# Raw score rows stored with no gap, and loaded four batches at a time

### Which function is being tuned?

```
matrix_bd = q_v @ p^T                             # raw scores, T x (2T-1)
matrix_bd = rel_shift(matrix_bd)[:, :, :, :T] * scale
scores = (q_u @ k^T) * scale + matrix_bd
attn = softmax(scores)
out = attn @ v
```

### What was edited?

The pitch of a row in `scratch_scores` becomes 272, which is what is stored of a row, so rows follow each other without a gap, and a group begins where the group before it ends. The four batch elements of a query that a load takes are then one run of 3 x 272 + 252 = 1068 columns, 4272 bytes, in HBM and in `bd`, which gets rows of 272 columns instead of 252. The load's inner pattern is this single run in place of four runs of 252 columns (1008 bytes). VectorE reads 252 of the 272 columns.

```diff
         self.STORED = 272
-        self.PITCH = 288
+        self.PITCH = 272
...
-        assert (self.WROWS - 1) * self.PITCH + self.STORED <= self.group_step()
+        assert self.STORED <= self.PITCH
 
     def group_step(self):
-        return self.WROWS * self.PITCH - self.WIN
+        return self.WROWS * self.PITCH
...
-        bd = sb("bd", [s.TT, BUFFERS, s.B, s.T])
+        bd = sb("bd", [s.TT, BUFFERS, s.B, s.PITCH])
...
-                sp.dma_start(bd[:, half % BUFFERS, first:end, :],
-                             dram(scratch, head * scratch.shape[1] + s.TT * a * query + s.WIN - 1 + first * s.PITCH,
-                                  [[query, s.TT], [s.PITCH, s.B // 2], [1, s.T]]))\
+                run = (s.B // 2 - 1) * s.PITCH + s.T
+                sp.dma_start(bd[:, half % BUFFERS, first:end, :].rearrange("p b t -> p (b t)")[:, 0:run],
+                             dram(scratch, head * scratch.shape[1] + HALF * a * s.group_step() + s.WIN - 1 + first * s.PITCH,
+                                  [[s.group_step(), HALF], [query, s.WIN], [1, run]]))\
                   .then_inc(bd_loaded[half % BUFFERS][part], 16)
...
-                                                   bd[:, half % BUFFERS, b, :], scale=-1.0, scalar=3.0e38,
+                                                   bd[:, half % BUFFERS, b, 0:s.T], scale=-1.0, scalar=3.0e38,
```

### What does the profiler show before the change?

How to read it: one execution, slowest core, us unless ns; L and a number is a source line. 1 busy time by engine, 2 the same in 40 slices (tenths; PEclk the granted TensorE clock), 3 DMA queues, 4 the chain that set the end, 5 groups by cost and what they waited for, 6 DMA issues and landing times.

```text
span 345.5 us, 5611 instructions; the slowest of 8 cores (337.3 to 345.5 us)
## 1 busy us (share of the span) xinstructions
PE 303.5 (88%) x1763; PEld 232.0 (67%) x1763; DVE 214.4 (62%) x581; ACT 161.6 (47%) x463; POOL 148.5 (43%) x108
## 2 busy tenths in 40 slices
PE   1699999999999998487988999989879899999960
PEld 1588787788888886343865677656657667767750
DVE  0496998485363003578352687777768788876543
ACT  3305460403030002667264687767768677544633
POOL 1367405485960000430912764448445945434300
PEclk9999999999999999569555599999999999999995
DMA  7974023513011000003998999998999999871004
GB/s 156 238 190 151 0 67 125 190 46 146 2 53 39 4 0 3 1 0 91 250 255 220 250 284 290 267 296 258 296 297 288 290 294 271 253 224 57 1 2 120
DMA packets 44619, 54.10 MB, mean 157 GB/s; under 512 B 4247, under 2 KB 42486, under 8 KB 43182
## 3 DMA queue, kind: packets, MB, share of 16 engines
q1 hardware_dynamic: 44590, 53.74, 54.2%
HBM read 27.76 MB, written 18.86 MB: 135 GB/s over the span
## 4 chain that ended last, share of the span: by engine, by line
DMA 28%; PE 17%; ACT 5%; DVE 5%; SPq 2%; issue 2%; ACTq 0%; DVEq 0%
DMA scratch_scores<-raw_sb 21%; DMA bd<-scratch_scores 6%; PE o_p L1147 6%; PE e_p L1129 3%; PE o_p L1116 2%; PE s_p L1102 2%; SPq L1002 1%; ACT parts L795 1%; ACT e_sb L1206 1%; PE raw_p L1166 1%; PE raw_p L1159 1%; ACT h_sb L1232 1%; DMA q_stack<-parts 1%; DVE x_neg L1259 1%; PE h_p L738 1%
## 5 line engine op out<-in xcount | busy, mean ns | idle before, releaser
L1069 POOL TENSOR_TENSOR e_sb<-e_sb,inverse 128x504 f32<-128x504 f32 x64 | 65.8, 1028 | 73.5 <-DVE inverse L1248 72.1
L375 PE MATMUL gram_p<-x_parts 128*128 128x512 f32 x336 | 83.2, 356 | 0.0
L1206 ACT ACTIVATE e_sb<-x_neg,neg_max 128x252 f32<-128x252 f32 x128 | 63.5, 498 | 38.6 <-DVE neg_max L1259 35.3
L1147 PE MATMUL o_p<-e_t,v_sb 128*32 128x128 f32 x512 | 69.7, 281 | 8.6 <-DVE y L1273 4.6
L375 PEld LDWEIGHTS gram_p<-x_parts 128*128 128x128 f32 x336 | 62.9, 188 | 10.9 <-issue 0.9
L1147 PEld LDWEIGHTS o_p<-e_t,v_sb 128*32 128x32 f32 x512 | 52.1, 112 | 20.8 <-issue 15.5
L1259 DVE CUSTOM_DVE_ANT_0 x_neg<-s_p,bd 128x252 f32<-128x252 f32 x128 | 48.2, 414 | 24.5 <-DMA bd<-scratch_scores 17.6
L316 POOL TENSOR_TENSOR x_raw<-x_raw,m_rows 128x3200 f32<-128x3200 f32 (+2 forms) x6 | 43.4, 7232 | 44.8 <-DMA x_raw<-in_x_rest 34.1
L1129 PE MATMUL e_p<-ident,e_sb 128*128 128x128 f32 x256 | 44.2, 298 | 0.0
L378 PE MATMUL gram_p<-x_parts 128*128 128x512 f32 x112 | 44.2, 395 | 0.0
L1199 ACT ACTIVATE raw_sb<-raw_p 128x272 f32<-128x272 f32 x112 | 37.6, 384 | 11.7 <-PE raw_p L1087 11.5
(11 more groups left out here) (173 smaller groups left out, 326.4 us busy)
## 6 DMA issues: line engine op xcount, KB each, us to landing
scratch_scores<-raw_sb SPq DMA_DIRECT2D x32, 544.0 KB, 7.8
bd<-scratch_scores SPq DMA_DIRECT2D x32, 504.0 KB, 5.9
x_raw<-in_x_rest SPq DMA_DIRECT2D x4, 1600.0 KB, 8.1
q_stack<-parts SPq DMA_DIRECT2D x24, 128.0 KB, 6.7
k_stack<-parts SPq DMA_DIRECT2D x24, 128.0 KB, 6.6
x_raw<-in_x_rest SPq DMA_DIRECT2D x1, 1536.0 KB, 10.7
x_in<-in_x_own SPq DMA_DIRECT2D x2, 512.0 KB, 8.9
x_raw<-in_x_rest SPq DMA_DIRECT2D x1, 768.0 KB, 7.7
```

The source lines that it names most:

```text
L375: nc.tensor.matmul(gram_p[bank][:, 0:2 * lags * s.D], high, data[:, t + lag:t + lag + lags, :, :].rearrange("p t a c -> p (t a c)"), start ...
L1069: nc.gpsimd.tensor_tensor(data, data, inverse[:, n % E_SLOTS, :].unsqueeze(2).to_broadcast([s.TT, 2, s.T]), ALU.mult).then_inc(normed, 1)
L1147: last = nc.tensor.matmul(o_p[rows, place:place + s.TT], v_sb[:, b, j, head // 2, cols], e_t[:, n % 2, c:c + s.TT], start=(j == 0), stop=( ...
L1206: nc.scalar.activation(e_sb[:, n % E_SLOTS, a, 0:s.T], x_neg[:, n % 2, a, :], ACT.Exp, scale=-1.0, bias=neg_max[:, n % 2, a:a + 1], accum_ ...
```

### How fast was the old version?

| what | value |
| --- | --- |
| time, median of 3 runs (lowest, highest) | 345.47 us (344.57, 347.5) |
| the profiled execution's own time | 347.44 us |
| its span on the slowest core (core 1) | 345.5 us |
| TensorE (matmul) busy | 303.5 us, 88% of the span |
| VectorE / ScalarE / GpSimd busy | 214.4 / 161.6 / 148.5 us |
| DMA packets, bytes | 44619, 54.10 MB |
| chain that ended last: DMA / TensorE / ScalarE / VectorE | 28% / 17% / 5% / 5% of the span |
| of it the stores `scratch_scores<-raw_sb` | 21% |
| of it the loads `bd<-scratch_scores` | 6% |
| stores: 32 of 544 KB, median from issue to landing | 7.8 us |
| loads: 32 of 504 KB, median from issue to landing | 5.9 us |

### Did it help?

The kernel now needs 17.7% more time.

The changed kernel takes 407.28 us (median of 6 runs, 404.97 to 410.18) against 345.62 us of the kernel before (6 runs, 344.57 to 347.5). The ratio is 1.177, with a 95% interval of 1.171 to 1.184: 61.7 us slower. One of the six runs of the changed kernel was in a slower state of the chip and is left out of the ratio. The profiled execution has a span of 403.2 us on its slowest core, core 3.

What follows compares the result with a forecast made beforehand. DMA engines bound attention, TensorE close behind. Loads 0.65 us cheaper per half, over 11 halves in 100 us, free 7 us of DMA time; a little over half counts, 4 us, giving 341.5 us, range 335.5 to 347 us.

Steps and rivals of the forecast that it cites:

- the price of the load: Attention loads: a half's two loads, 3.4 us now, would cost 2.7 us at 400 GB/s, 0.65 us less.
- The rate: Load pieces at a full DMA share: about 1 KB go at 305 GB/s, long input rows at 400 GB/s.
- The other side: Attention loads: bytes set the DMA rate as eight cores share memory; 0.98 MB more adds 3.4 us; no separate chance.
- DMA bounds the stage: Attention: DMA engines are the first bound, share 0.95 to 0.99 at 277 to 296 GB/s from 200 to 300 us.
- the chain of waits runs through stores and loads: Attention, 200 to 300 us: waits run through the scratch's stores and loads; behind about 300 us on TensorE alone.
- TensorE comes close behind: Attention: TensorE is the second bound, busy 92.3 of 100 us, so it can use at most 7.7 us there.
- the issuing queue would do the same work as before: Issue of the attention loads: the queue's work, like VectorE's, stays the same; no time added.

### Why was the prediction wrong?

The prediction was 341.5 us, with a range up to 347 us, and it gave slower by over 1% a chance of 0.13. The measured time is 407.28 us.

**The main cause.** The changed load names its pieces in HBM as 8 groups of 16 queries, and with a count of 8 outside, where it was 128, the chip gave them to 8 of its 16 DMA engines. Behind the last store, with loads alone in flight, the mean DMA share is 0.51 to 0.55. A load's semaphore has 8 increments at the landing where it had 16, and one at the issue; packets under 512 B are 256 fewer over 32 loads, 8 per load. With the same runs, bytes and pitch, but 16 as the outer count, the kernel took 358.32 us; with each load split into two of 4 groups it took 480.48 us, and the share with loads alone was 0.26. So 49 of the 61.7 us go when all 16 engines carry the loads. The Trainium skill states the rule, in "DMA: Bandwidth & Descriptors", section "Why a DMA increments its semaphore by 16 and not by 1": the number of engines is the largest up to 16 that divides the slowest counts of both sides. By that rule 8 and 128 give 8 engines, and the traces agree: 8 increments at the landing here, and 11 and 10 in the kernel before with its loads cut into 88 and 40 queries.

**How that becomes time.** In what follows a half is one head's scores for half of the queries, 16 halves in all. An engine that carries loads has, per half, 32 runs of 269 ns (8.6 us), its 64 store pieces of 53 ns (3.4 us), and 3 pieces of 8192 bytes of the query and key stacks of 437 ns (1.3 us): 13.3 us. That is the measured step from half to half, 199.6 us / 15. Before, the same sum was 3.9 + 3.5 + 1.3 = 8.7 us for a measured step of 9.3 us. The stores suffer with the loads, though their pieces are as long as before and take 53 ns each, before 55: of the 16 increments of a store's semaphore, 8 now come within 3.7 us of the issue and 8 from 10.5 us on (medians of 32 stores), where before all came at 5.8 to 7.8 us. A store is waited for until the last of them, so it lands 11.3 us after issue, before 7.8, and the stores stand first in the chain. TensorE waits: its busy time in 100 us of the stage falls from 92.3 to 76.1 us, and its granted clock there is 0.82 of the full 2.4 GHz in the mean, as it drops to 1.2 GHz seven times, each time during or just after a stretch of 2 to 4 us without a matmul.

**The step that failed first** is the price of the load. The prediction saw "512 pieces of 1008 bytes into one of 128 pieces of 4272 bytes" and priced both by bytes and a rate for a full share of 16 engines: 0.65 us of DMA time less per half. The measured step from half to half grew by 4.0 us, as 8 engines carried what 16 had carried. The prediction never asked which engines would get the pieces. That the first count of the load's pattern in HBM is now 8, where it was 128, stands in the diff.

**The rate was wrong too.** The prediction took 400 GB/s for long pieces from a stretch in which input rows arrived at a share of 0.39, and 305 GB/s for short pieces from the full attention stage, and laid the difference to length. Another stretch with input rows, from 60 to 70 us, gives 164 / 0.47 = 349 GB/s in the same trace. With long runs on all 16 engines, at the old pitch and with the gaps between the rows filled beforehand, the stage moved 294 GB/s at a share of 1.00; with the gaps filled and the loads left in short pieces it moved 288 GB/s at 0.97. The load time per engine and half was 3.95 us against 3.81 us, not 2.7 against 3.4, and the kernel with long runs took 349.51 us against 345.23 us. So length brought no gain that 10.7% more bytes didn't eat.

**The other side** was named as bytes that set the DMA rate, at 348.9 us. As a mechanism this is near what the kernel with long runs at the old pitch showed (4.3 us for 1.77 MB more, where 290 GB/s gives 6.1 us); no run here tells why bytes would set it. For the change's own 0.98 MB it is a small part of the loss.

**What held:** DMA bounds the stage, and the chain of waits runs through stores and loads. That TensorE comes close behind held for the kernel before.

**A smaller miss** is that the issuing queue would do the same work as before: a load's issue took 632 ns in the median in place of 366. On the chain of waits these issues have 1.9% of the span in place of 1.3%, some 3 us more.

**What stays open.** With 16 as the outer count the changed load still leaves 12.5 us over the kernel before. They fit the loads' pieces: 294 ns for 4272 bytes, where four short pieces took 245 ns; 49 ns x 16 pieces x 16 halves is 12.6 us. That this is all is not shown, as the stores' pieces took longer there too (59.8 ns, before 55.2). The queue is not it: a load's issue took 549 ns in the median, but these issues have 0.9% of the span on the chain of waits, before 1.3%. Nor is it the run's length alone, as 4464 bytes took 247 ns at the old pitch. Those two kernels with long runs differ in the pitch and in the order in which a load goes through queries and partitions, and no run parted these. That the partitions may matter is suggested by another run: the kernel before, with its two loads per half cut at 64 queries in place of 4 batch elements, had 16 engines busy and the same pieces, and took 365.28 us, with a median of 78 ns per piece in place of 46. On this the Trainium skill, in "SBUF — State Buffer", section "Door 1: The DMA port swizzle", says that partitions 0 to 63 reach only 8 of SBUF's 16 DMA ports; the 78 ns agree, though that run also lets VectorE wait for both loads of a half at its first step, and takes the pieces in another order. Whether the same lies behind the 12.5 us was not tried.

### What carries over to other kernels?

Before a DMA's cost is reckoned by bytes or by the length of its pieces, look at the outermost count of its pattern on both sides: here 8 engines in place of 16 cost 49 us, and longer pieces gave nothing that could be seen. In these profiles a DMA share that stood at a half or a quarter with loads alone in flight, and small packets that went missing in a multiple of the number of DMAs, meant that few engines had the work. Increments of one store's semaphore that come in two groups, far apart, point to the same. A rate for pieces of another length holds only for the traffic in which it was read; take it from a stretch as full as the one it is used for.

### What did the runs show that was not expected?

A load to 64 partitions at a time, on 16 engines and with the same pieces of 1008 bytes, took 365.28 us where the kernel before, beside it, took 345.85 us, though the small packets (4247), 16 increments per load at the landing and the full share (1.04) say that every engine worked. And a run of 4272 bytes took 169 ns in the median with four engines on the loads, 251 ns with eight and 279 ns with sixteen (there with the pieces in another order): the fewer engines, the faster each of them, which is why 8 engines cost less than twice the load time of 16 (8.60 against 4.71 us per half).
